# An attention and feed-forward block on one core: K loads tied to the k write per head half, a reordered opening, and output steps inside the last batch

### What does this kernel compute?

```python
# x is 8 x 1024 x 256; 16 heads of 16; hidden 1024
xn = layernorm(x)
# attention branch
u, v, q, k = split(silu(xn @ W1 + b1), 4)
attn = silu(einsum('bqhd,bkhd->bhqk', qh, kh)) / S
av = einsum('bhqk,bkhd->bqhd', attn, vh)
y = (layernorm(av * u) * gamma + beta) @ W2 + b2
# feed-forward branch, ternary weights
h = gelu((layernorm(xn) * ln1_g + ln1_b) @ ternary(w1).T + b1)
out = (layernorm(h) * ln2_g + ln2_b) @ ternary(w2).T + b2
return x + y + out
```

### What does the change do?

In load_k only the k write is waited for, and each load is cut by head half, with a semaphore for each; load_q is cut the same way. In the opening both parts of W1 are split ahead of the first normalisation, the first k and q products stand ahead of the V products, and products of the identity run on TensorE at its start (36) and ahead of the first projection (8). The table of fillers is reordered. In the last batch zt.0, zs.0, zt.1, a.0, zs.1 and a.1 stand in rounds 25 to 28; the others stay behind the last group. Bank turns are counted over the whole sequence. The core of the diff:

```diff
+WARM = (36, 8)
...
 TABLE = (
-    "zt.0 zt.1 zs.0",
-    "",
-    "zs.1 zt.2 a.0",
-    "",
-    "",
-    "zt.3 zs.2 a.1",
-    "a.2",
-    "",
-    "",
-    "zs.3 a.3 y.0",
-    "u.0.0 k.1.0",
-    "",
-    "q.1.0",
-    "px u.1.0",
-    "u.0.1 y.1 y.2 k.1.1",
-    "",
-    "",
-    "u.1.1 q.1.1",
-    "vs.1",
-    "f1.0.0 f1.0.1 f1.1.0 f1.1.1 f1.2.0 gelu.0 f1.2.1 ln2.0 y.3 f1.3.0",
-    "",
-    "nrm2.0 f1.3.1",
-    "g.0.0 g.0.1",
-    "",
-    "f1.4.0 f1.4.1 f1.5.0 gelu.1 f1.5.1 ln2.1 gelu.2",
-    "f2.0 f1.6.0",
-    "g.1.0",
-    "g.1.1 nrm2.1",
-    "",
-    "f2.1 ln2.2",
-    "f1.6.1 g.2.0",
-    "",
-    "",
-    "f1.7.0 g.2.1",
-    "ln1 f2.2",
-    "",
-    "xn.0 f1.7.1 xt.0 xn.1",
-    "",
-    "g.3.0 g.3.1",
+    "zt.0",
+    "zs.0 zt.1",
+    "",
+    "a.0",
+    "zs.1",
+    "a.1",
+    "zs.2 zs.3 zt.2",
+    "vs.1 a.2 zt.3",
+    "a.3",
+    "",
+    "px y.1 u.1.1 u.1.0",
+    "",
+    "k.1.0 q.1.0 y.0",
+    "",
+    "u.0.0",
+    "",
+    "",
+    "k.1.1",
+    "q.1.1",
+    "",
+    "u.0.1 y.2",
+    "f1.0.0",
+    "",
+    "f1.0.1 f1.1.0 f1.1.1 f1.2.0 f1.2.1 gelu.0 y.3 ln2.0 f1.3.0",
+    "f1.3.1",
+    "nrm2.0",
+    "f1.4.0",
+    "g.0.0",
+    "g.0.1 f1.4.1",
+    "",
+    "f1.5.0 f2.0 f1.5.1",
+    "gelu.1 f1.6.0 g.1.0 gelu.2 g.1.1 ln2.1 f1.6.1",
+    "nrm2.1",
+    "f2.1",
+    "g.2.0 f1.7.0",
+    "",
+    "",
+    "ln1 g.2.1 f1.7.1",
+    "",
+    "xn.0 ln2.2 f2.2",
+    "g.3.0",
+    "g.3.1 nrm2.2 xt.0",
+    "xn.1 f2.3",
+    "",
+    "g.4.0 g.4.1",
     "xt.1",
-    "nrm2.2",
-    "f2.3 xn.2",
-    "g.4.0 g.4.1",
-    "xt.2",
-    "xn.3",
-    "f2.4",
+    "xn.2 f2.4 xt.2",
+    "",
+    "k.0.0",
     "g.5.0",
-    "k.0.0",
-    "g.5.1 gelu.3 v.0 v.1",
-    "ln2.3 f2.5",
-    "xt.3",
-    "nrm2.3 v.2",
-    "",
-    "v.3 g.6.0",
-    "",
-    "g.6.1 q.0.0",
+    "g.5.1 gelu.3 v.0 xn.3 v.1",
+    "f2.5",
+    "ln2.3",
+    "xt.3 v.2",
+    "nrm2.3",
+    "q.0.0 g.6.0",
+    "",
+    "k.0.1 g.6.1",
+    "q.0.1",
     "f2.6",
-    "",
-    "k.0.1",
-    "g.7.0",
+    "g.7.0 v.3",
     "g.7.1",
-    "q.0.1",
     "",
     "vs.0 f2.7",
 )
-SLOTS = [[(n.split(".")[0], *map(int, n.split(".")[1:])) for n in row.split()] for row in TABLE]
+
+
+def parsed(row):
+    return [(n.split(".")[0], *map(int, n.split(".")[1:])) for n in row.split()]
+
+
+SLOTS = [parsed(row) for row in TABLE]
 assert len(SLOTS) == GROUPS
 
+OPENING = parsed("ln1 xn.0 xn.1 xt.0 xn.2 xt.1 k.0.0 q.0.0 xn.3 xt.2 v.0 xt.3 v.1 k.0.1 q.0.1 v.2 v.3 vs.0")
+
+CLOSING = {25: parsed("zs.0 zt.0 zt.1"), 26: parsed("a.0"), 27: parsed("zs.1"), 28: parsed("a.1")}
...
+def steps_of(b, n):
+
+    for g in (2 * n, 2 * n + 1):
+        for s in SLOTS[g]:
+            x = b + 1 if is_next(s) else b - 1 if s[0] in POST else b
+            if 0 <= x < NB:
+                yield x, s
+    if b == NB - 1:
+        for s in CLOSING.get(n, ()):
+            yield b, s
+
+
+REMAINING = [s for s in ORDER if s[0] in POST and s not in CLOSED]
+SEQUENCE = ([(0, s) for s in OPENING] + [xs for b in range(NB) for n in range(ROUNDS) for xs in steps_of(b, n)]
+            + [(NB - 1, s) for s in REMAINING])
+PIECES = [xs for xs in SEQUENCE if xs[1][0] in FILLERS]
...
-        def z_of(i):
-
-            return zX if i % 2 else yT
+        def z_of(x, i):
+
+            return (yT, yT, zX, yT)[i] if x == NB - 1 else (yT, zX, yT, zX)[i]
 
...
-            def write_parts(b, c, h, reused):
-
-                if reused and h == 0:
-
-                    sp.wait_ge(s_score, 2 * GROUPS * (b - 1) + 2 * PHASE * (c + 1))
+            def write_parts(x, c, h):
+
+                if x and h == 0:
+
+                    sp.wait_ge(s_score, 2 * GROUPS * (x - 1) + 2 * PHASE * (c + 1))
                 cols = slice(h * HALF, (h + 1) * HALF)
 
                 n = 2 * (NH * c + h)
-                sp.wait_ge(s_split, 8 * b + n + 1)
+                sp.wait_ge(s_split, 8 * x + n + 1)
                 for r in range(PARTS):
                     sp.dma_start(kd[c][:, r * DH:(r + 1) * DH, cols], kst[:, r, :].bitcast(F32)).then_inc(s_kw, 16)
-                sp.wait_ge(s_split, 8 * b + n + 2)
+                sp.wait_ge(s_split, 8 * x + n + 2)
                 for r in range(PARTS):
                     sp.dma_start(qd[c][:, r * DH:(r + 1) * DH, cols], qst[:, r, :].bitcast(F32)).then_inc(s_qw, 16)
 
-            def load_k(b, c, h):
-
-                written = 4 * WROTE * b + WROTE * (NH * c + h + 1)
-                sp.wait_ge(s_kw, written)
-                sp.wait_ge(s_qw, written)
-                pairs = slice(c * PPC, (c + 1) * PPC)
+            def load_k(x, c, h, o):
+
+                sp.wait_ge(s_kw, 4 * WROTE * x + WROTE * (NH * c + h + 1))
+                pairs = slice(c * PPC + o, (c + 1) * PPC, 2)
                 cols = slice(h * HALF, (h + 1) * HALF)
                 kv = kd[c].rearrange("(e w) r n -> e r w n", e=2)
                 for e in range(2):
                     for at_row, first, rows in ((0, 0, QROWS), (QROWS, DH, DH), (QROWS + DH, 0, DH)):
                         sp.dma_start(KS[e * TERMS + at_row:e * TERMS + at_row + rows, pairs, cols].bitcast(F32),
-                                     kv[e, first:first + rows, :, cols]).then_inc(s_kst[c][h], 16)
-
-            def load_q(b, c, h, reused):
-
-                if reused:
-
-                    user = GROUPS * b if c else GROUPS * (b - 1) + PHASE
+                                     kv[e, first:first + rows, o::2, cols]).then_inc(s_kst[c][h][o], 16)
+
+            def load_q(x, c, h, o):
+
+                if x or c:
+
+                    user = GROUPS * x if c else GROUPS * (x - 1) + PHASE
                     sp.wait_ge(s_score, 2 * (user + RUN * (h + 1)))
+                sp.wait_ge(s_qw, 4 * WROTE * x + WROTE * (NH * c + h + 1))
                 cols = slice(h * HALF, (h + 1) * HALF)
                 qv = qd[c].rearrange("(e w) r n -> e r w n", e=2)
                 for e in range(2):
                     for at_row in (0, QROWS):
-                        sp.dma_start(QS[e * TERMS + at_row:e * TERMS + at_row + QROWS, :, cols].bitcast(F32),
-                                     qv[e, :, :, cols]).then_inc(s_qst[h], 16)
-
-            def store(b):
-                for i in range(2):
-
-                    wait_evacuated(sp, b + 1, ("a", 2 * i + 1))
-                    ts = slice(i * T // 2, (i + 1) * T // 2)
-                    sp.dma_start(ov[b, :, ts, :], part[:, ts, :]).then_inc(s_out, 16)
-
-            def body(b, first=False, last=False):
-                if not first:
-                    store(b - 1)
+                        sp.dma_start(QS[e * TERMS + at_row:e * TERMS + at_row + QROWS, o::2, cols].bitcast(F32),
+                                     qv[e, :, o::2, cols]).then_inc(s_qst[h][o], 16)
...
             for h in range(NH):
-                write_parts(0, 0, h, False)
-                load_k(0, 0, h)
-                load_q(0, 0, h, False)
-            body(0, first=True)
-            for b in range(1, NB - 1):
+                write_parts(0, 0, h)
+                for o in range(2):
+                    load_k(0, 0, h, o)
+                    load_q(0, 0, h, o)
...
             V_.memset(ones[:, :], 1.0).then_inc(s_ones, 1)
-            step(-1, "ln1")
+            step(0, "ln1")
             split_w1(False)
+            dve.drain()
+            split_w1(True)
             dve.wait_ge(s_b1, 32)
-            for s in PRO:
+            for s in OPENING:
                 if s != ("ln1",):
-                    step(-1, *s)
-                if s == ("xn", 0):
-                    split_w1(True)
...
-            def scores(b, g, first):
+            def scores(b, g):
 
                 c, h, o, t = where(g)
-                if g % PHASE in (0, T // 2):
-
-                    pe.wait_ge(s_kst[c][g % PHASE // (T // 2)], K_STACKED * (b + 1))
-                if g % RUN == 0:
-
-                    pe.wait_ge(s_qst[h], Q_STACKED * (DC * b + c + 1))
+                if g % PHASE < RUN and t % 4 == 0:
+
+                    pe.wait_ge(s_kst[c][t // 4][o], K_STACKED * (b + 1))
+                if t == 0:
+
+                    pe.wait_ge(s_qst[h][o], Q_STACKED * (DC * b + c + 1))
                 for j in range(4):
...
+            def warm_up(count):
+
+                for _ in range(count):
+                    mm(SP[:, 0, 0:P], ident[:, :], ident[:, :], start=True, stop=True)
...
-                if g == 3:
+                if g == 0:
+
+                    pe.wait_ge(s_abs, 2)
+                    pe.wait_ge(s_ones, 1)
+                    mm(OP[:, 1, 0:2], ones[:, :], asum[:, :], start=True, stop=True).then_inc(s_tot, 1)
+                elif g == 3:
...
             pe.wait_ge(s_ident, 1)
-            for s in PRO:
-                if s == [s for s in PRO if s[0] in ("k", "q", "v")][0]:
-
+            warm_up(WARM[0])
+            for s in OPENING:
+                if s == [s for s in OPENING if s[0] in ("k", "q", "v")][0]:
+
+                    warm_up(WARM[1])
```

(220 more changed lines are left out.)

117 lines of the change are left out of this document (59 added, 58 removed).

### What did one profiled run look like?

How to read it: one execution, slowest core, us unless ns; L and a number is a source line. 1 busy time by engine, 2 the same in 40 slices (tenths; PEclk the granted TensorE clock), 3 DMA queues, 4 the chain that set the end, 5 groups by cost and what they waited for, 6 DMA issues and landing times.

```text
span 1571.5 us, 25337 instructions
## 1 busy us (share of the span) xinstructions
PE 1473.2 (94%) x9826; PEld 779.0 (50%) x9826; DVE 897.5 (57%) x1716; ACT 1207.9 (77%) x1269; POOL 101.4 (6%) x193
## 2 busy tenths in 40 slices
PE   4599999999999999999989999999999999999987
PEld 3245454545545555454545545455454555545434
DVE  4447644576546754476545764467554676447544
ACT  1378787887878888687878888788787888868783
POOL 2000100001000100001000010000100010000000
PEclk9699999999999999999999999999999999999999
DMA  4623116430345204352063311653034610535100
GB/s 151 147 67 69 55 33 143 117 84 5 78 109 134 55 15 112 90 108 55 14 148 89 73 55 33 143 122 79 2 74 114 135 54 14 114 88 108 28 1 28
DMA packets 62312, 123.43 MB, mean 79 GB/s; under 512 B 7664, under 2 KB 9328, under 8 KB 61168
## 3 DMA queue, kind: packets, MB, share of 16 engines
q1 hardware_dynamic: 62192, 121.81, 32.8%
HBM read 79.84 MB, written 41.94 MB: 77 GB/s over the span
## 4 chain that ended last, share of the span: by engine, by line
issue 66%; PE 22%; POOLq 4%; ACT 2%; DVE 2%; DMA 2%; POOL 1%; DVEq 0%; SPq 0%; ACTq 0%
PE outs L949 8%; PE scores L930 5%; POOLq L524 2%; PE fill L986 2%; PE fill L1020 2%; PE fill L1004 2%; ACT attn L557 2%; PE fill L1036 1%; PE fill L1013 1%; DMA KS<-k_scratch 1%; DMA q_scratch<-qst 1%; POOLq L516 1%; POOL rs L510 1%; POOLq L500 1%; PE fill L995 0%
## 5 line engine op out<-in xcount | busy, mean ns | idle before, releaser
L557 ACT ACTIVATE attn<-scores 128x1024 f32<-128x1024 f32 x1024 | 991.0, 1024 | 257.6 <-PE scores L930 253.7
L949 PE MATMUL outs<-attn,V 128*32 128x512 f32 x4096 | 499.6, 606 | 0.0
L930 PE MATMUL scores<-QS,KS 64*128 64x512 f32 x2048 | 395.6, 455 | 48.5 <-DMA KS<-k_scratch 24.4
L930 PEld LDWEIGHTS scores<-QS,KS 64*128 64x128 f32 x2048 | 165.0, 186 | 346.1 <-ACT attn L557 258.6
L949 PEld LDWEIGHTS outs<-attn,V 128*32 128x32 f32 x4096 | 108.0, 110 | 242.0 <-issue 241.8
L820 DVE TENSOR_TENSOR tmp<-fill,l2g 128x512 f32<-128x512 f32 x128 | 88.5, 691 | 112.3 <-PE fill L1013 105.6
L803 DVE SCALAR_TENSOR_TENSOR hid<-fill,ratq,fb1b 128x512 f32<-128x512 f32 x128 | 96.1, 751 | 66.3 <-PE fill L1004 62.9
L1020 PE MATMUL fill<-Wq,hgh 128*128 128x256 f32 x512 | 131.9, 295 | 1.9 <-DVE hgl L827 1.1
L986 PE MATMUL fill<-xp,W1h 128*128 128x512 f32 x384 | 126.6, 411 | 0.8 <-ACT qst L563 0.8
L1020 PE MATMUL fill<-Wq,hgl 128*128 128x256 f32 x512 | 125.0, 282 | 0.0
L1020 PEld LDWEIGHTS fill<-Wq,hgh 128*128 128x128 f32 x512 | 97.4, 190 | 22.4 <-issue 16.1
(11 more groups left out here) (110 smaller groups left out, 1358.9 us busy)
## 6 DMA issues: line engine op xcount, KB each, us to landing
QS<-q_scratch SPq DMA_DIRECT2D x128, 256.0 KB, 7.6
k_scratch<-kst SPq DMA_DIRECT2D x64, 256.0 KB
q_scratch<-qst SPq DMA_DIRECT2D x64, 256.0 KB
KS<-k_scratch SPq DMA_DIRECT2D x64, 256.0 KB, 4.3
KS<-k_scratch SPq DMA_DIRECT2D x128, 128.0 KB, 5.2
xin<-in_x SPq DMA_DIRECT2D x8, 1024.0 KB, 8.2
out_dram<-part SPq DMA_DIRECT2D x16, 512.0 KB, 2.6
w1raw<-in_W SPq DMA_DIRECT2D x1, 1024.0 KB, 7.1
```

The source lines that it names most:

```text
L557: nc.scalar.activation(attn_of(g)[:, 2 * hf:2 * hf + 2, :], SP[:, 2 * hf:2 * hf + 2, :], ACT.Silu).then_inc(s_silu, 1)
L930: ins = mm(SP[:, j, :], KS[rows, pair, t * P:(t + 1) * P], QS[rows, pair - c * PPC, h * HALF:(h + 1) * HALF], start=True, stop=True)
L949: ins = mm(OP[32 * j:32 * j + 32, g // RUN % 2, :], V[:, t, c * HPC // 2 + j, o * DH:o * DH + 2 * DH], attn_of(g)[:, n, :], start=(o == 0 ...
```

### How fast was the old version?

| | |
|---|---|
| median of 3 runs | 1576.9 us (1576.82 to 1580.53) |
| the profiled execution | 1573.26 us |
| its span | 1571.5 us |
| TensorE matmul busy | 1473.2 us (94%) |
| ScalarE busy | 1207.9 us (77%) |
| VectorE busy | 897.5 us (57%) |
| mean DMA rate | 79 GB/s |

### What happened to the run time?

Faster: a run takes 4.4% less time than it did.

The changed kernel takes 1509.1 us (median of 4 runs, 1508.56 to 1510.76) against 1578.7 us of the kernel before (median of 4 runs, 1576.82 to 1581.8; three of them gave the 1576.9 above): the ratio is 0.9559, with an interval of 0.9539 to 0.9579. The profiled execution took 1508.56 us, with a span of 1506.8 us; beside the span of before, 1571.5 us, that is 64.7 us. The rest is mostly that the profiled execution of before, with 1573.26 us, was quicker than all four timed runs.

A forecast was written before the change was run, and what follows sets the result against it. The prediction took TensorE to bound the kernel over most of its length. Gains of 20 + 15 + 8 less 2 made 41 us, from 1576.9 to 1536 us, with 1522 to 1555 us in 8 of 10 cases.

The forecast's parts named there:

- the price of the middle: Between the first and last SiLU: 20 us off for the K loads, less 2 us for new waits, 18 us.
- The opening: Kernel start: with k and q ahead of V, scores start some 13 us earlier, plus 2 us from clock; 15 us off.
- The credit of 2 us for the early identity products: At the kernel's start: early products and the missing gap should raise the clock and give 2 us more.
- The end: After the last output step: two of four pairs, at half clock, move into rounds where TensorE waits for ScalarE; 8 us off.
- The K stall: Once per batch: dropped q wait, half loads and earlier k and q products exceed eight waits of 24.4 us; 20 us off.
- the reserve: In the batches: of 24.4 us of K waits only 20 us taken off, as doubled load issues may keep a little.
- The reordered table: Inside a batch: the new filler order may make new waits on VectorE or ScalarE; 2 us given back.

### Why was the prediction wrong?

The direction and the places were right, the size was not: 1536 us was forecast, 1509.1 measured. The failing step is the price of the middle, the stretch from the first SiLU to the last: 18 us forecast (20 for the K wait, less 2 for the reordered table), 39.7 measured. Both of its terms were off, the first too small, the second with the wrong sign.

- **The opening: 15 us forecast, 17.2 measured.** The step said that k and q ahead of the V products let the q write go out near 27 us instead of 38. It went out at 26.45, and the first SiLU started at 40.6 instead of 57.8 us. The step had TensorE's own products set the start, at work until about 42 us. They were done at 36.5, and the scores waited 3.3 us for the q load. The credit of 2 us for the early identity products was misplaced: without them the first SiLU started at 40.4 us and the kernel took 1510.8 us. What the step did not count is a shorter way from the q write to the scores, 13.3 us instead of 19.0. The dropped wait for the q write is 1.9 us of that; the rest goes with the halved q load, which no run tried alone. With the wait put back the kernel took 1516.0 us, 7 more: 1.9 in the opening and 5.0 in the first batch, whose K wait was 4.2 us instead of 1.0, with half clock behind it.

- **The end: 8 us forecast, 7.8 measured.** Two of the four output pairs left the stretch behind the last attention product. The step put all four at half clock, but the last pair of the kernel before, with 1.68 us, was at full clock, and only the first pair, with 2.92, and most of the second were at half; in the changed kernel this stretch has full clock. Moving the pairs isn't all of it: with the old table in the changed kernel that stretch was 20.7 us, not 16.2, since the old order makes both remaining products wait, 3.36 and 2.35 us, for splits of z, and run at half clock. So the near hit on 8 us is in part luck.

- **The K stall: 20 us forecast, about 28 measured. This is the first mis-sized term.** In the kernel before, TensorE stood once per batch until a load of K had landed, 24.4 us in eight waits. The step took these and kept some 4 us back. With the wait for the q write moved in the kernel before and nothing else, the stretch from the first to the last SiLU went from 1489.7 to 1461.3 us, 28.4 less. TensorE's idle time is 24.0 of this (the K waits fell from 24.4 to 2.5 us, the rest are waits for normalised rows and for ScalarE), so the reserve was too large. The other 4.4 us are busy time for the same work, and TensorE's clock accounts for them: behind four of the stalls, and behind one wait for normalised rows, the granted clock was half for 3.4 us each. In such a stretch 16 attention products took 2.87 us instead of 1.92. The five stretches went, and one of 7 us came in the last batch. With 18 products that compute nothing run in each of seven stalls, the clock stayed at 1.00, and batches 1 to 7 took 1295.5 instead of 1300.7 us, though these products ran 6 us longer than the waits they filled; 3.9 us less waiting for normalised rows is in that gain too. The Trainium skill has the cost under "TensorE: Matmul & The Clock Gate", Terms: the penalty is the time spent throttled times one minus the granted share. For the five stretches of 3.4 us in the trace of before, estimated by that page, this is 8.5 us; less the same for the new one, 5 us are left, and the measured 4.4 agree. The same page's Part 1 says that the half clock is the default and that activity lifts it; the run with TensorE kept busy in the stalls agrees, with no stretch of half clock left in batches 1 to 7. The granted clock stood in the profile before the forecast; it was used for the opening and the end and not for the stalls.

- **The reordered table: 2 us of loss forecast, about 11 us of gain measured in the middle. This is the larger miss.** The step treated the table as a risk, apart from the earlier k and q products, which it counted with the K wait. With the q wait moved in the kernel before, the middle was 1461.3 us; the whole change has 1450.0. Undoing the table alone in the changed kernel took it from 1509.1 to 1525.5 us; its trace, of a slower execution, has 15.0 us more in the middle and 4.5 at the end. Of the 11 us, 6.3 are idle time of TensorE. Between 80 and 1440 us the last 2.5 us of K wait and 3.5 us of waits for normalised rows are gone, and the wait for ScalarE fell from 5.0 to 2.8 us; new waits for VectorE's part of the feed-forward branch (the tile hid) took back 2.6. The other 5.0 us are busy time, of which some 3.4 are clock: the last batch of the kernel with only the wait moved had a stretch of 7 us at 0.52, which the changed kernel has not. The remaining 1.6 us were not taken apart.

- **What removes the stall.** The forecast named three things at once (q wait, halves, earlier k and q) and was right that together they exceed the wait. They overlap: the moved wait alone gave 1542.0 us, the new table alone 1545.8, which is 38 and 34 us off 1579.8, and the K wait fell from 23.1 to 2.5 and 7.6 us. In the middle the two alone gave 28.4 and 29.8 us and the whole change 39.7, so the split into 28 for the stall and 11 for the table holds for the wait moved first; with the table first it is 30 for the table and 10 for the rest. The moved wait gained about 4 us of lead and not all of the 7.5 us between q write and load, because the load still waits for its k write: in one batch it was issued 9.2 us after that write, where before it was 13.1. The Trainium skill, "DMA: Bandwidth & Descriptors", Anatomy of one DMA — SWDGE (gpsimd) path, puts the fixed cost of a transfer that GpSimd issues at about 2 us, most of it the confirmation of the last byte, and warns that this can be long when the write goes to device memory. The writes here are issued by SyncE and share the queue with loads. Between a write and the load that waited for it 5.7 to 9.2 us passed, so the measured time is the one to reckon with.

The main cause of the measured 70 us, then, is that TensorE no longer stands still in the batches: its idle time in the stretch from the first to the last SiLU fell from 51.4 to 21.1 us, and with the half clock behind it this was worth 39.7 of the 64.7 us that the two traces differ by. Of those, 28 go with the moved q wait and 11 with the rest of the change, the table above all, in this order of counting; the opening is worth 17.2 and the end 7.8 us. The measured medians differ by 5 us more than the two traces, since the profiled execution of before was quicker than its timed runs.

### What carries over to other kernels?

Price a stall of a busy TensorE as the listed wait plus half of the half-clock stretch behind it: here four of seven waits of about 3 to 4 us cost up to 1.7 us more, and a stall that can't be removed can be filled with products that compute nothing. When a table of fillers is reordered, read the small waits of every engine pair as well as the largest one; waits of 2 us and less, and the clock lost behind them, were worth more than the 2 us set aside for the table, and on the other side. Where several edits attack one wait, try each alone: here each of two took 28 to 30 us off the middle, and both together with the halved loads 39.7.

### What did the runs show of the hardware?

- A wait of 2.0 us on normalised rows was enough once for a stretch of half clock (window 1108 to 1112 us, granted clock 0.63), and with the new table alone a K wait of 1.7 us was, while three of the seven K waits of before, 2.7, 3.0 and 3.3 us, left no such stretch. The same wait does not cost the same each time.
- 88 passes of identity products in the opening, 9.64 us and 3.62 us of TensorE, changed neither the start of the first SiLU (40.6 against 40.4 us) nor, within the runs, the time.
- From the k write to scratch (two transfers of 256 KB) to the load that waits for it, 5.7 us passed in the opening of the changed kernel (25.06 to 30.77) and, in the kernel before with the q wait moved, 9.2 us inside a batch (599.43 to 608.64), where the transfer engines were 0.74 busy.
